# Three maximum slots and lumped projections in the first unit, paired scores and whole value products in the last, in a two-layer attention kernel

## What was changed

Unit 0's maxima use three slots (PSUM banks 0 to 5) in place of two, and the projections move to banks 6 and 7 (four banks for the first six). In the order of unit 0 the two halves of a key projection follow one another, and the value projections come two at a time. The memsets of the second key buffer wait for the shift rows of unit 0 and are cut into 26 pieces. In the last unit scores go in pairs of banks (2-3 and 4-5), one exponential takes a pair of 1024 columns, and the values are multiplied in one piece of 512 queries.

```diff
-                items += {0: key_pieces(c + 4)[:1], 1: key_pieces(c + 4)[1:], 4: [("kl", c + 4)]}.get(x, [])
-            if x >= 2 and x - 2 < tiles:
-                items.append(("vp", c, x - 2))
-            if x == 1 + tiles:
+                items += {0: key_pieces(c + 4), 3: [("kl", c + 4)]}.get(x, [])
+            if x in (2, 5):
+                items += [("vp", c, k) for k in range(tiles)][2 * (x // 5):2 * (x // 5) + 2]
+            if x == (5 if tiles > 2 else 2):
                 items.append(("v", c))
...
-            items += [("score", u, kt, 0)] + a[:1] + [("score", u, kt, 1)] + a[1:]
...
+            if u == LAST:
+                items += [("pair", u, kt, t) for t in range(PAIRS)] + held
+                items += [before + (x,) for x in ((2,) if kt else (0, 1))]
...
-proj_bank = lambda x: score_bank(PROJ_USE[x])
+PAIR_SLOTS = ((2, 4), (4, 6))
+pair_slot = lambda kt, t: slice(*PAIR_SLOTS[(PAIRS * kt + t) % 2])
+pair_exps = lambda p: SPU * LAST + 2 * (p + 1) + (p >= PAIRS)
+TAIL_BANK = 6
+EARLY = (6, 7, 4, 5, 6, 7)
+proj_bank = lambda x: (EARLY + (6, 7))[min(PROJ_USE[x], len(EARLY) + PROJ_USE[x] % 2)]
+USES0 = CHUNKS * QB * PAIRS
+use_bank = lambda n: 2 * (n % 3 if n < USES0 else n % SLOTS)
...
-        WAY = [[1, 3, way0], [1, 3, 3]]
+        WAY = [[1, 6, 0], [1, 3, 3]]
...
-            for r in range(2):
-                pool.memset(keys[1][64 * r + TERMS:64 * r + 64, :, :].bitcast(F32), 1.0).then_inc(S["key_ones"], 1)
+            pool.wait_ge(S["shift_rows"], 1)
+            for c in range(CHUNKS):
+                for r in range(2):
+                    pool.memset(keys[1][64 * r + TERMS:64 * r + 64, :, c * CW:c * CW + cwidth(c)].bitcast(F32), 1.0)\
+                        .then_inc(S["key_ones"], 1)
...
+                if what == "pair":
+                    kt, t = item[2:]
...
+                    act.wait_ge(S["s_ready"], pair_exps(PAIRS * kt + t))
+                    act.activation(PR[:, (KT * u + kt) % STEP, 2 * t:2 * t + 2, :], ps[:, pair_slot(kt, t), :], ACT.Exp)\
+                       .then_inc(S["exp_done"], 2)
...
             def fill(n):
-                if n >= SLOTS:
-                    pe.wait_ge(S["p1_free"], n - SLOTS + 1)
+                back = 3 if n < USES0 else SLOTS
+                if n >= back:
+                    pe.wait_ge(S["p1_free"], n - back + 1)
...
+            def score_pair(u, kt, t):
+
+                p = PAIRS * kt + t
+                if p == 1:
+                    pe.wait_ge(S["exp_done"], SPU * u)
+                if p >= 2:
+                    pe.wait_ge(S["exp_done"], pair_exps(p - 2))
+                for r in range(2):
+                    row = slice(64 * r, 64 * r + 64)
+                    pe.matmul(ps[:, pair_slot(kt, t).start + r, :], keys[(u // NHALF) % 2][row, t, kt * P:(kt + 1) * P],
+                              QU[row, u % 3, t, :], start=True, stop=True, tile_position=(64 * r, 0))\
+                      .then_inc(S["s_ready"], 1)
...
             def values(u, kt, part):
-                a, w = part * QH // 2, QH // 2
-                if part == 0:
+                a, w = (0, QH) if part == 2 else (part * QH // 2, QH // 2)
+                if part != 1:
```

More of the change, by code:

```diff
@@ L72 @@
 LAG = 3
+LAST = UNITS - 1
 cwidth = lambda c: min(CW, SK - c * CW)
@@ L82, in order1 @@
     items += [("kl", 1)] + key_pieces(2) + [("kl", 2)] + key_pieces(3) + [("kl", 3)]
-    halves = {1: ("ln", 1), 2: ("nx", 1), 3: ("xt", 1), 4: ("q", 1), 5: ("ql", 1)}
+    halves = {(1, 6): ("ln", 1), (2, 4): ("nx", 1), (2, 7): ("xt", 1), (3, 1): ("q", 1), (3, 4): ("ql", 1)}
     slot = lambda u, i, x: [(w, u, i) + divmod(x, PAIRS) for w in ("hi", "lo")]
@@ L89, in order1 @@
             if c + 4 < CHUNKS:
-                items += {0: key_pieces(c + 4)[:1], 1: key_pieces(c + 4)[1:], 4: [("kl", c + 4)]}.get(x, [])
-            if x >= 2 and x - 2 < tiles:
-                items.append(("vp", c, x - 2))
-            if x == 1 + tiles:
+                items += {0: key_pieces(c + 4), 3: [("kl", c + 4)]}.get(x, [])
+            if x in (2, 5):
+                items += [("vp", c, k) for k in range(tiles)][2 * (x // 5):2 * (x // 5) + 2]
+            if x == (5 if tiles > 2 else 2):
                 items.append(("v", c))
-            if x == 6 and c in halves:
-                items.append(halves[c])
+            if (c, x) in halves:
+                items.append(halves[c, x])
     items += [("parts", 0), ("vt", 0)]
@@ L120, in order1 @@
             before = ("values",) + ((u, kt - 1) if kt else (u - 1, KT - 1))
-            items += [("score", u, kt, 0)] + a[:1] + [("score", u, kt, 1)] + a[1:]
[L122 to L125, removed]
+            if u == LAST:
+                items += [("pair", u, kt, t) for t in range(PAIRS)] + held
+                items += [before + (x,) for x in ((2,) if kt else (0, 1))]
+            else:
+                items += [("score", u, kt, 0)] + a[:1] + [("score", u, kt, 1)] + a[1:]
+                if kt or u:
+                    items.append(before + (0,))
+                items += [("score", u, kt, 2)] + b[:1] + [("score", u, kt, 3)] + b[1:] + held
+                if kt or u:
+                    items.append(before + (1,))
             held.clear()
-            if kt or u:
-                items.append(before + (1,))
             if u and kt == 0:
@@ L138, in order1 @@
                 items.append(("sqrt", SQRT_AT.index(kt)))
-    return items + [("values", UNITS - 1, KT - 1, x) for x in range(2)] + [("end", UNITS - 1), ("out", UNITS - 1)]
+    return items + [("values", LAST, KT - 1, 2), ("end", LAST), ("out", LAST)]
 WAY_AT = (5, 8, 20, 23)
@@ L303, in build @@
         way0 = 2 * (output_use(UNITS - 2) % SLOTS)
-        WAY = [[1, 3, way0], [1, 3, 3]]
+        assert way0 == 0
+        WAY = [[1, 6, 0], [1, 3, 3]]
         kparts = nc.dram_tensor("kparts", [SPLIT, P, SK], F32, kind="Internal").ap()
@@ L666, in _ @@
                     exp_tile(n, PR[:, (KT * u + kt) % STEP, h, :], ps[:, score_bank(n), :])
+                if what == "pair":
+                    kt, t = item[2:]
+                    if t == 0:
+                        back = KT * u + kt - STEP
+                        act.wait_ge(S["av_done"], APU * (back // KT) + back % KT + 1)
+                    act.wait_ge(S["s_ready"], pair_exps(PAIRS * kt + t))
+                    act.activation(PR[:, (KT * u + kt) % STEP, 2 * t:2 * t + 2, :], ps[:, pair_slot(kt, t), :], ACT.Exp)\
+                       .then_inc(S["exp_done"], 2)
                 if what == "tail":
@@ L670, in _ @@
                     n = SPU * u + HG
-                    exp_tile(n, PTAIL[:, :], ps[:, score_bank(n), :])
+                    exp_tile(n, PTAIL[:, :], ps[:, TAIL_BANK if u == LAST else score_bank(n), :])
                 if what == "end":
@@ L905, in _ @@
                     n = USE1["hi", u, i, qb, t]
-                    bank = 2 * (n % 2)
+                    bank = use_bank(n)
                     dve.wait_ge(S["p1_ready"], n + 1)
@@ L1049, in proj_free @@
                 n = PROJ_USE[item]
-                if n < 3:
+                back = 4 if n < len(EARLY) else 2
+                if n < back:
                     return
-                what, u = PROJ[n - 3]
+                what, u = PROJ[n - back]
                 s, count = {"k": ("k_l", u + 1), "v": ("v_out", u + 1), "vt": ("v_out", VG + HG),
@@ L1067, in max_half @@
                 row = slice(64 * r, 64 * r + 64)
-                return pe.matmul(ps[:, 2 * (n % 2) + r, 0:cwidth(i)], QU[row, u % 3, t, qb * P:(qb + 1) * P],
+                return pe.matmul(ps[:, use_bank(n) + r, 0:cwidth(i)], QU[row, u % 3, t, qb * P:(qb + 1) * P],
                                  keys[g % 2][row, t, i * CW:i * CW + cwidth(i)], start=True, stop=True,
@@ L1081, in score_tile @@
                   .then_inc(S["s_ready"], 1)
+            def score_pair(u, kt, t):
[9 more added lines that the diff above has]
+                      .then_inc(S["s_ready"], 1)
             def tail_tile(u):
                 n = SPU * u + HG
-                pe.wait_ge(S["exp_done"], n - 2)
+                pe.wait_ge(S["exp_done"], SPU * u if u == LAST else n - 2)
                 for t in range(PAIRS):
-                    i = pe.matmul(ps[:, score_bank(n), :], TK[:, u // NHALF, t, :], QU[:, u % 3, t, :],
+                    i = pe.matmul(ps[:, TAIL_BANK if u == LAST else score_bank(n), :], TK[:, u // NHALF, t, :], QU[:, u % 3, t, :],
                                   start=(t == 0), stop=(t == PAIRS - 1))
@@ L1101, in values @@
                     i = pe.matmul(ps[32 * h:32 * h + 32, ACC, a:a + w], Vf[:, v0:v0 + 32],
-                                  PR[:, (KT * u + kt) % STEP, h, a:a + w], start=(kt == 0 and part == 0), stop=False,
+                                  PR[:, (KT * u + kt) % STEP, h, a:a + w], start=(kt == 0 and part != 1), stop=False,
                                   skip_group_check=True, tile_position=(0, 32 * h))
@@ L1226, in _ @@
```

(10 more changed lines are left out.)

## The computation

```python
q, k, v = layernorm(x) @ Wq + bq, ctx @ Wk + bk, ctx @ Wv + bv
x = x + softmax(q k^T / sqrt(8)) v @ Wo + bo          # 16 heads, 1024 x 6404 scores each
z = layernorm(x)
nx = layernorm(z, ln1); z = z + causal_attention(nx)  # 16 heads, 1024 x 1024
nx2 = layernorm(z, ln2)
moe = sum over the 2 best of 8 experts of gate * (gelu(nx2 @ fc1 + b1) @ fc2 + b2)
out = x + z + moe
```

## The kernel as it stood

| stretch, us | what runs | TensorE busy | VectorE busy | ScalarE busy | GpSimd busy | clock |
|---|---|---|---|---|---|---|
| 40 to 80 | maxima of unit 0, projections | 33.43 | 31.73 | 4.08 | 0 | 0.50 |
| 80 to 120 | the same | 34.32 | 33.13 | 4.50 | 0 | 0.50 |
| 120 to 160 | the same | 36.78 | 35.82 | 3.20 | 0 | 0.50 |
| 160 to 200 | end of it, hand-over to the scores | 17.28 | 37.68 | 3.61 | 20.58 (2 instructions) | 0.50 |
| 240 to 280 | scores and values of unit 0, maxima of unit 1 | 40.00 | 39.78 | 35.32 | 0 | 1.00 |
| 1120 to 1160 | last unit | 37.54 | 8.02 | 33.70 | 0 | 0.96 |
| 1200 to 1240 | last unit | 40.00 | 0 | 38.35 | 0 | 1.00 |

### Its profile

How to read it: one execution, slowest core, us unless ns; L and a number is a source line. 1 busy time by engine, 2 the same in 40 slices (tenths; PEclk the granted TensorE clock), 3 DMA queues, 4 the chain that set the end, 5 groups by cost and what they waited for, 6 DMA issues and landing times.

```text
span 1604.9 us, 27822 instructions
## 1 busy us (share of the span) xinstructions
PE 1473.8 (92%) x11616; PEld 591.3 (37%) x11616; DVE 1251.5 (78%) x1438; ACT 1070.0 (67%) x1979; POOL 64.0 (4%) x56
## 2 busy tenths in 40 slices
PE   5889499999999999999999999999999688888999
PEld 2344233333333333333333333333333243333333
DVE  5788999999999899999999999996120656862433
ACT  1110068888888788888888888887889343566333
POOL 8000500000000000000000000000000000000000
PEclk7555589999999999999999999999999686899999
DMA  6112250000014000003300001000023171000000
GB/s 213 60 63 58 47 61 1 1 8 1 1 23 58 11 1 8 2 1 51 41 1 8 1 2 22 1 1 1 1 40 51 33 90 73 1 1 1 0 0 14
DMA packets 25115, 42.39 MB, mean 26 GB/s; under 512 B 4382, under 2 KB 16646, under 8 KB 24350
## 3 DMA queue, kind: packets, MB, share of 16 engines
q1 hardware_dynamic: 24526, 39.83, 13.0%
q10 hardware_dynamic: 464, 0.79, 0.1%
HBM read 30.90 MB, written 9.70 MB: 25 GB/s over the span
## 4 chain that ended last, share of the span: by engine, by line
PE 46%; DVE 45%; DMA 2%; ACT 2%; SPq 2%; issue 2%; ACTq 0%; DVEq 0%
DVE PM L908 39%; PE ps L1101 12%; PE ps L1079 11%; PE ps L1068 6%; PE ps L1409 3%; PE ps L1378 3%; DVE C L1015 2%; PE ps L1334 2%; PE ps L1367 2%; DMA flat<-k2parts 1%; PE ps L1208 1%; SPq L455 1%; DVE C L795 1%; PE ps L1353 1%; PE ps L1185 1%
## 5 line engine op out<-in xcount | busy, mean ns | idle before, releaser
L616 ACT ACTIVATE PR<-ps 128x512 f32<-128x512 f32 (+2 forms) x1792 | 947.5, 584 | 202.7 <-PE ps L1079 114.2
L908 DVE TENSOR_REDUCE PM<-ps 128x2 f32<-128x1024 f32 (+1 forms) x832 | 975.4, 1184 | 53.8 <-PE ps L1068 48.0
L1068 PE MATMUL ps<-KS,QU 64*128 64x512 f32 (+1 forms) x1664 | 590.3, 482 | 49.7 <-DVE PM L908 35.9
L1079 PE MATMUL ps<-QU,KS 64*128 64x512 f32 x1600 | 575.0, 454 | 4.9 <-ACT PR L616 4.9
L1101 PE MATMUL ps<-PR,Vf 128*32 128x256 f32 x6400 | 517.9, 394 | 3.5 <-issue 2.9
L1079 PEld LDWEIGHTS ps<-QU,KS 64*128 64x128 f32 x1600 | 239.7, 186 | 337.8 <-ACT PR L616 295.3
L1068 PEld LDWEIGHTS ps<-KS,QU 64*128 64x128 f32 x1664 | 237.7, 199 | 100.2 <-DVE PM L908 54.0
L1101 PEld LDWEIGHTS ps<-PR,Vf 128*32 128x32 f32 x6400 | 128.2, 108 | 277.5 <-issue 148.2
L1015 DVE TENSOR_REDUCE C<-ps 128x1 f32<-128x128 f32 (+7 forms) x128 | 92.1, 753 | 37.7 <-PE ps L1336 36.3
L736 ACT ACTIVATE PR<-ps,b1c 128x512 f32<-128x512 f32 x64 | 43.9, 687 | 82.4 <-PE ps L1378 82.4
L806 DVE RECIPROCAL RD<-ps 128x16 f32<-128x16 f32 x16 | 4.1, 254 | 106.3 <-PE ps L1133 106.3
(11 more groups left out here) (156 smaller groups left out, 593.6 us busy)
## 6 DMA issues: line engine op xcount, KB each, us to landing
KS<-kparts SPq DMA_DIRECT2D x24, 400.2 KB
kparts<-K SPq DMA_DIRECT2D x12, 512.0 KB, 3.2
ctxT<-in_ctxT SPq DMA_DIRECT2D x12, 256.0 KB, 4.9
KS<-kparts SPq DMA_DIRECT2D x96, 32.0 KB
flat<-q2parts SPq DMA_DIRECT2D x18, 128.0 KB
flat<-k2parts SPq DMA_DIRECT2D x18, 128.0 KB
flat<-in_fc1T SPq DMA_DIRECT2D x1, 2048.0 KB
flat<-in_fc2T SPq DMA_DIRECT2D x1, 2048.0 KB
```

Source lines behind the costliest of these rows:

```text
L616: act.activation(dst, src, ACT.Exp).then_inc(S["exp_done"], 1)
L908: dve.tensor_reduce(PM[:, 2 * t:2 * t + 2, qb, i], ps[:, bank:bank + 2, 0:cwidth(i)], AX.X, ALU.max)\
L1068: return pe.matmul(ps[:, 2 * (n % 2) + r, 0:cwidth(i)], QU[row, u % 3, t, qb * P:(qb + 1) * P], keys[g % 2][row, t, i * CW:i * CW + cwidth ...
L1079: pe.matmul(ps[:, score_bank(n), :], keys[(u // NHALF) % 2][row, t, kt * P:(kt + 1) * P], QU[row, u % 3, t, :], start=True, stop=True, til ...
```

## On the chip

New time over old: 0.9662, so faster.

The changed kernel takes 1549.09 us (median, 1540.96 to 1551.91) against 1595.14 us (1592.33 to 1600.66) before: a ratio of 0.9662, 95% interval 0.9624 to 0.9701, or about 46 us less. Its profiled execution took 1551.91 us, with a span of 1550.1 us.

A forecast was written before the change was run, and what follows sets the result against it. The prediction took VectorE's maximum reductions to set the pace until about 1108 us, then TensorE until 1244 us. Gains of 19 + 12 + 10 = 41 us gave 1552 us, range 1536 to 1569.

The forecast's parts named there:

- The three places: Hand-over from first maxima to scores, first unit and last unit, all on the path setting the end: 41 us together.
- The hand-over: From first maxima to scores: two VectorE subtractions at L795, read as held until each GpSimd memset ends; gain 19 us.
- The first unit: From 40 to 160 us, third slot and lumped projections let TensorE run ahead: 11 of 19.6 us waiting, plus 1 before.
- The last unit: All-TensorE key tiles of 2.23 us: whole values save a fixed cost, about 0.2 us times 50 tiles, gain 10 us.
- The later stages only move earlier: Stages after the changed places were to shift earlier only; no gain or loss of their own was forecast.
- The feared way to a slower kernel: Last unit, two pair slots: scores, exponentials, values run serially, 3.8 us a tile, 78 us more, near 1640 us; slower: 0.03.

## Afterwards

### Why the prediction came true, and where its reasons did not

The kernel became 46 us faster, where 41 were forecast. The three places were the right ones: their gains add up to 49.2 us, of which 3.35 were given back in the stage between. One gain was sized too low, and one came out at its size although its reason was wrong, which is luck.

**The hand-over: 19 us forecast, 20.4 measured. This is the main cause.** After unit 0's maxima VectorE splits them into three bf16 parts. Two of its small conversions waited for a GpSimd memset, 10.26 and 10.59 us, each until a memset that filled half of a key buffer (10.76 us on average) had ended. These are the VectorE groups of the kernel before from 179 to 203 us (busy us, mean ns), and GpSimd in the same stretch (start us, length us):

```profile
L795 DVE CAST C<-C 128x16 bf16<-128x16 f32 x2 | 20.8, 10412 | 0.1
...
L796 DVE TENSOR_TENSOR C<-C 128x16 f32<-128x16 f32 x2 | 0.3, 175 | 0.1
```

```profile
179.37 21.58 POOL L598 MEMSET KS<- 32x12808 f32 x2 [144.01 <-PE ps L1215]
```

With the memsets alone moved behind this point and cut into 26 pieces, the hand-over fell from 24.43 to 3.97 us and the kernel took 1580.16 us against 1599.65, a ratio of 0.9883 (0.9844 to 0.9923). With them cut and not moved it took 5.37 us, a conversion then lasting 0.44 to 0.77 us in place of 0.2. One step was wrong in its words: the prediction called the held instructions subtractions. The trace names them as conversions from f32 to bf16 (CAST at L795). The subtraction between them took 0.19 us at 190.21, beside the second memset; the one after them, at 201.03, came after both. With the pieces at the old moment two subtractions took 0.19 us each in the middle of them. So not every VectorE instruction is held: the subtractions are not, nor are the reductions that ran beside the memsets (0.38 us for the one at 179.52, which reads SBUF, as in the runs with no memset beside it).

The Trainium skill, page "SBUF — State Buffer", section "SBUF: two separate sides", says that VectorE and GpSimd share a pair of ports under a lock which is held for a whole instruction, that VectorE takes it in a two-port mode, which an f32 copy within SBUF triggers, and that a VectorE instruction with two SBUF inputs meets it only against a GpSimd instruction that reads SBUF. By that rule a memset, which reads nothing, holds the conversions and not the subtractions; the trace agrees, with 10.26 us against 0.19 us.

**The first unit: 12 us forecast, 18.0 measured.** The step that failed is the size. The prediction took 11 of VectorE's 19.6 us of waiting, and 1 from before, because TensorE at half clock would be the next limit. With three slots alone just that happened: unit 0's maxima ended 13.6 us earlier, from 80 to 120 us TensorE was busy 40.00 of 40 us at a clock of 0.50, and a chunk took 10.64 us. The lumped projections (both key halves in a row, the value products two at a time) got no price in the prediction. Alone, with two slots, they ended the maxima only 4.5 us earlier. With three slots they made TensorE's part of a chunk short enough for VectorE to set the pace even at half clock, where a projection of 512 keys took 2.00 us in one lump and 1.15 us for each of its halves apart. From 110 to 120 us, at a clock of 0.50 in both, VectorE was busy 9.68 of 10 us and TensorE 9.28 in the changed kernel, against 9.35 and 10.00 with three slots alone.

The lumps are not shown to be all of the 4.4 us beyond the three slots. The prediction allowed a gain beyond its own only if the clock rose, and it did rise in part: from 80 to 120 us it was 0.76, where it was 0.50 before. How the 4.4 us divide between the shorter lumps and the higher clock stays open.

**The last unit: 10 us forecast, 10.8 measured, and the reason fell.** The prediction took TensorE for the limit and put the whole gain, 0.2 us a tile, down to the fixed cost of the second value product. But with paired scores and wide exponentials, and the values still in halves, the unit took 117.5 us, against 126.4 before and 115.6 with the full change: 8.9 of the 10.8 us came without whole values, and once it ran evenly two tiles took the same 4.07 us. Two halves directly after one another cost 1.00 us, the same as one whole. The 0.57 and 0.63 us before came with score products between the halves; directly behind the first, a second value product cost nothing more. Whole values without the pairs made the unit 157.4 us long, slower by 31 us in its one execution. There four single score products share three banks, ScalarE was idle some 0.6 us a tile and a tile took 2.66 us at full clock; in part of the unit the clock was lower as well (0.52 from 1160 to 1200 us). In the changed kernel a tile takes 2.035 us with TensorE busy 36.81 and ScalarE 36.89 of 40 us: the loop between the two sets it, not one of them. How the 8.9 us divide between the order (both score pairs first, then both halves) and the exponential of 1024 columns stays open.

The Trainium skill, page "TensorEngine Tiling (Array Packing)", section "Key Properties", says that a change of tiling mode drains TensorE. By that rule fewer turns between scores (64-row tiles) and values (32-column tiles) save time; the durations agree, with 1.20 us for two halves apart and 1.00 together, but no run here separates the drain from other costs of a turn.

**"The later stages only move earlier": nearly.** From the first row products to the closing product of unit 6 the changed kernel gave back 3.35 us: 919.2 us against 915.9. In the six other profiled executions the same stretch took 910.9 to 915.1, so it spreads by some microseconds without this change. Part of the excess is one TensorE pause of 2.46 us at 206 us, for which the profile shows no releaser; the kernel before has one of 2.23 us at 524 us in its chain. What places such pauses stays open. The feared way to a slower kernel, in which scores, exponentials and values of a tile no longer overlap with only two pair slots and a tile takes 3.8 us, did not come.

### What to carry to other kernels

When a tiny VectorE instruction lasts ten microseconds, look at what GpSimd runs at that moment: cut the memset, or start it where VectorE only reduces out of PSUM. A third buffer brings a gain only up to the producer's own pace; beyond that the producer has to get cheaper, here at least in part by projections that are not interleaved. Before a gain is put down to merging two instructions, price them directly in a row as well as apart: the cost may be that of the work between them, and merging without more buffers can starve the next engine.

### What was unexpected of the hardware

- TensorE busy for 40.00 of 40 us was granted a clock of 0.50 throughout (three slots, 80 to 120 us), while with three slots and lumps it was granted 0.76 in the same stretch with 30.99 us busy. Of the two, the stretch with more busy time in the records had the lower clock.
- A VectorE conversion of 128 x 16 elements took 10.26 us beside a long memset and 0.44 to 0.77 us beside short ones, while a subtraction of the same size took 0.19 us in both cases.
- Two value products of 256 queries, 16 instructions in a row, and one of 512, 8 instructions, both took 1.00 us.
